# Axial attention: row units mixed one unit ahead of their values, next to the first channel block

**Profiler page.** How to read it: one execution, slowest core, us unless ns; L and a number is a source line. 1 busy time by engine, 2 the same in 40 slices (tenths; PEclk the granted TensorE clock), 3 DMA queues, 4 the chain that set the end, 5 groups by cost and what they waited for, 6 DMA issues and landing times.

```text
span 586.4 us, 12647 instructions; the slowest of 8 cores (560.7 to 586.4 us)
## 1 busy us (share of the span) xinstructions
PE 489.9 (84%) x4896; PEld 452.3 (77%) x4896; DVE 371.9 (63%) x851; ACT 234.9 (40%) x701; POOL 200.7 (34%) x197
## 2 busy tenths in 40 slices
PE   5889899989877968988888777897778889877797
PEld 4778788879767957877887777887677778877797
DVE  3779989999868744665565554465455546545532
ACT  4566667766647313333333123333123333331110
POOL 0736666666642422222222222222122222212231
PEclk9889999999988689898898889988798998888899
DMA  7979999997876254444455453433555344345554
GB/s 181 268 175 204 236 244 239 250 245 200 223 182 147 58 134 135 128 137 134 145 167 155 162 163 109 149 117 115 158 162 162 119 149 132 112 138 162 162 158 165
DMA packets 62682, 96.50 MB, mean 165 GB/s; under 512 B 6304, under 2 KB 43680, under 8 KB 62624
## 3 DMA queue, kind: packets, MB, share of 16 engines
q1 hardware_dynamic: 62624, 95.71, 58.9%
HBM read 76.81 MB, written 18.87 MB: 163 GB/s over the span
## 4 chain that ended last, share of the span: by engine, by line
PE 45%; DMA 35%; issue 6%; DVE 5%; POOL 4%; SPq 3%; ACT 1%; DVEq 0%; POOLq 0%; ACTq 0%
PE v_ps L369 29%; DMA y<-x_grp 24%; DMA x_turned<-x_pix 7%; PE y_ps L352 6%; PE score_bank L340 5%; POOL x_lo L665 4%; DVE y L597 3%; PE v_ps L352 2%; PE y_ps L312 2%; SPq L243 2%; DMA x_turned_last<-x_pix 1%; DMA arrivals<-x_cols 1%; DMA small<-gamma 1%; DVE probs_turned_even L572 1%; SPq L230 1%
## 5 line engine op out<-in xcount | busy, mean ns | idle before, releaser
L369 PE MATMUL v_ps<-y_hi,wv_hi 128*128 128x384 f32 x384 | 146.6, 382 | 66.0 <-DVE y L597 66.0
L673 POOL TENSOR_TENSOR y_lo<-y,y_hi 128x384 fp32r<-128x384 f32 x96 | 95.5, 1004 | 288.1 <-ACT y_hi L484 286.1
L484 ACT CAST y_hi<-y 128x384 fp32r<-128x384 f32 x96 | 48.5, 512 | 247.6 <-PE v_ps L369 243.2
L369 PE MATMUL v_ps<-y_lo,wv_hi 128*128 128x384 f32 x384 | 140.0, 365 | 0.0
L369 PE MATMUL v_ps<-y_hi,wv_lo 128*128 128x384 f32 x384 | 139.7, 364 | 0.0
L369 PEld LDWEIGHTS v_ps<-y_hi,wv_hi 128*128 128x128 f32 x384 | 79.5, 207 | 77.2 <-DVE y L597 73.0
L590 DVE TENSOR_TENSOR y<-y_ps,y 128x384 f32<-128x384 f32 x96 | 76.6, 867 | 49.7 <-PE y_ps L352 49.6
L597 DVE SCALAR_TENSOR_TENSOR y<-v_ps,small,y 128x384 f32<-128x384 f32 x96 | 52.6, 610 | 86.0 <-DMA y<-x_grp 86.0
L572 DVE STREAM_TRANSPOSE probs_turned_even<-probs_even 32x128 f32<-32x128 f32 x315 | 94.5, 300 | 3.9
L352 PE MATMUL y_ps<-probs_turned_even,x_turned 96*64 96x96 f32 x1760 | 82.0, 250 | 0.6 <-DVE probs_turned_even L572 0.6
L352 PEld LDWEIGHTS y_ps<-probs_turned_even,x_turned 96*64 96x64 f32 x1760 | 75.1, 139 | 8.5 <-issue 7.5
(11 more groups left out here) (66 smaller groups left out, 616.3 us busy)
## 6 DMA issues: line engine op xcount, KB each, us to landing
x_turned<-x_pix SPq DMA_DIRECT2D x172, 192.0 KB, 5.8
y<-x_grp SPq DMA_DIRECT2D x24, 768.0 KB, 6.1
out<-y SPq DMA_DIRECT2D x46, 384.0 KB, 2.5
arrivals<-x_cols SPq DMA_DIRECT2D x47, 192.0 KB, 6.3
qk<-x_cols SPq DMA_DIRECT2D x28, 192.0 KB, 6.4
x_turned_last<-x_pix SPq DMA_DIRECT2D x20, 192.0 KB, 5.7
y<-x_cols SPq DMA_DIRECT2D x12, 192.0 KB, 7.5
qk_line<-x_cols SPq DMA_DIRECT2D x9, 192.0 KB, 6.7
```

The lines of the kernel that those rows point to most:

```text
L369: mm = pe.matmul(v_ps[m][:, 0:UP], w[:, k, m * P:(m + 1) * P], ys[:, k, :], start=(k == 0 and n == 0), stop=(k == KT - 1 and n == TERMS - 1))
L484: act.copy(y_hi[:, k, :], y[:, k, group(g)]).then_inc(y_hi_done, 1)
L673: pool.tensor_tensor(y_lo[:, k, :], y[:, k, group(g)], y_hi[:, k, :].bitcast(F32), ALU.subtract)\
```

**Timings so far.**

| | before |
|---|---|
| time, median of 2 runs | 586.66 us (582.2 to 591.12) |
| profiled execution | 588.26 us; span of its slowest core 586.4 us (cores 560.7 to 586.4) |
| PE busy / DVE / ACT / POOL | 489.9 / 371.9 / 234.9 / 200.7 us |
| granted TensorE clock, 80 to 120 us (columns) | 1.00, DMA 245 GB/s |
| granted TensorE clock, 380 to 420 us (rows) | 0.88, DMA 140 GB/s |
| first take_output of group 0 / of the group 20 steps later starts | 216.73 / 551.92 us |
| chain that ended last | values L369 29%, DMA y<-x_grp 24% |
| VectorE idle before take_output (L597), for y<-x_grp | 86.0 us |

**Computes.**

```python
q = einsum('bchw,oc->bohw', x, wq) + bq      # o = 64
k = einsum('bchw,oc->bohw', x, wk) + bk
v = einsum('bchw,oc->bohw', x, wv) + bv      # o = 512
att_h = softmax(einsum('bchw,bcgw->bwhg', q, k), axis=-1)
out_h = einsum('bcgw,bwhg->bchw', v, att_h)
att_w = softmax(einsum('bchw,bchg->bhwg', q, k), axis=-1)
out_w = einsum('bchg,bhwg->bchw', v, att_w)
return gamma * (out_h + out_w) + x
```

**Patch.** Row units are mixed one step later: unit COLS+g+1 in step g, after the first channel block and after the scores of unit COLS+g+2, where it was unit COLS+g+2 after the third block. Ahead of the values only one row unit is mixed, not two. On the queue, step g now holds the four turned lines of unit COLS+g+2, the stores of group g, and the residual of group g+1; the last turned line of a step no longer belongs to the unit after it. VectorE turns the probabilities ahead of take_output, and divides after the adds. Values, scores and mixes are the same in number.

```diff
-        place = [u % 2 if u <= COLS + 1 else 0 for u in range(UNITS)]
+        place = [u % 2 if u <= COLS else 0 for u in range(UNITS)]
@@ sync
-            for g in range(-2, ROWS):
-                for j in range(LINES):
-
-                    if g >= 0 and j == LINES - 1:
-                        for m in range(KT):
-                            if m % 2 == 1 or g == ROWS - 1:
-                                ms = slice(m, m + 1) if g == ROWS - 1 else slice(m - 1, m + 1)
-                                sp.wait_ge(out_done, g * KT + m + 1)
-                                sp.dma_start(out_blocks[:, ms, group(g)],
-                                             y[:, ms, group(g)]).then_inc(out_stored, 16)
-                    line = (COLS + g + 2) * LINES + j + TURNED
-                    if line < UNITS * LINES:
-                        load_turned(line)
-                    if g == 0 and j == 0:
-                        load_rest(0)
-                if 0 <= g < ROWS - 1:
+            for line in range(COLS * LINES + TURNED, (COLS + 2) * LINES):
+                load_turned(line)
+            for g in range(ROWS):
+                if COLS + g + 2 < UNITS:
+                    for j in range(LINES):
+                        load_turned((COLS + g + 2) * LINES + j)
+                if g == 0:
+                    load_rest(0)
+                for m in range(KT):
+                    if m % 2 == 1 or g == ROWS - 1:
+                        ms = slice(m, m + 1) if g == ROWS - 1 else slice(m - 1, m + 1)
+                        sp.wait_ge(out_done, g * KT + m + 1)
+                        sp.dma_start(out_blocks[:, ms, group(g)], y[:, ms, group(g)]).then_inc(out_stored, 16)
+                if g < ROWS - 1:
                     load_rest(g + 1)
@@ tensor
-            scores(COLS + 2)
-            for u in range(COLS, COLS + 2):
-                for j in range(LINES):
-                    mix(u, j)
+            for j in range(LINES):
+                mix(COLS, j)
             for g in range(ROWS - 1):
-                u = COLS + g + 2
+                u = COLS + g + 1
                 for k in range(KT):
                     for m in range(KT):
                         values(g, k, m)
-                    if k == 0 and u + 1 < UNITS:
-                        scores(u + 1)
-                    if k == 2 and u < UNITS:
+                    if k == 0:
+                        if u + 1 < UNITS:
+                            scores(u + 1)
                         for j in range(LINES):
                             mix(u, j)
@@ scalar
-            exps(COLS + 2)
             split_wv(KT - 1)
 ...
             for g in range(ROWS):
-                u = COLS + g + 2
+                u = COLS + g + 1
+                if u + 1 < UNITS:
+                    exps(u + 1)
                 for k in range(KT):
                     if g + 1 < ROWS:
                         split_y(g + 1, k)
-                    if k == 0 and u + 1 < UNITS:
-                        exps(u + 1)
@@ vector
-            row_max(COLS + 2)
+            for j in range(LINES):
+                add_row(W + j)
             turn(COLS + 1)
-            for j in range(LINES):
-                if j == 2:
-                    divide(COLS + 2)
-                add_row(W + j)
-            for j in range(LINES):
-                if j == 1:
-                    turn(COLS + 2)
-                add_row(W + LINES + j)
             dve.wait_ge(bias_done, 1)
             for g in range(ROWS):
-                u = COLS + g + 2
+                u = COLS + g + 1
                 if u + 1 < UNITS:
                     row_max(u + 1)
-                    divide(u + 1)
                 if u < UNITS:
                     for j in range(LINES):
                         add_row(u * LINES + j)
+                if u + 1 < UNITS:
+                    divide(u + 1)
+                    turn(u + 1)
                 for m in range(KT):
                     take_output(g, m)
-                if u + 1 < UNITS:
-                    turn(u + 1)
@@ gpsimd, split_y
                 if g == 0 and k == 1:
-                    pool.wait_ge(mix_done, (COLS + 2) * LINES)
+                    pool.wait_ge(mix_done, (COLS + 1) * LINES)
```

**Forecast.** In the row half a step was taken to end on the late residual load; 3.8 us less in each of 21 steps is 80 us, plus 5, less 3: 587 - 82 = 505 us, 8 times in 10 between 488 and 532.

**Effect.** Change in run time: -16.0%.

The changed kernel takes 491.75 us (median of 11 runs) against 586.55 us (10 runs): a ratio of 0.840, with a 95% interval of 0.835 to 0.844. The profiled execution's slowest core has a span of 485.2 us, where it was 586.4. In nearly all executions of the kernels of the first and the third experiment cores 4 to 7 had a lower granted clock (0.93 to 0.96 in the profiled ones) than cores 0 to 3, so no ratio is given for those two and cores 0 to 3 are read beside their medians; the middle of these four is 574.0 us before and 482.0 us after the change.

A forecast was written before the change was run, and what follows sets the result against it.

The forecast's parts named there:

- What bounds a step: Row half: a step ends on the late residual load, with TensorE standing 66.0 us; the change takes it off the path.
- Which part of the change does it: Row half: mixing after the first block and queueing only turned lines free by then bring the residual load forward.
- The length of a step: Row half: TensorE's matmuls, scores and mix make 11.9 us, with hand-overs 12.5 to 13; 13 taken, from 16.8.
- hand-overs: Row-half step: allowance on top of TensorE's 11.9 us of work, bringing it to 12.5 to 13 us.
- Crowding: Transfers that now lie closer together: 3 us taken off the gain.
- The ends: First step and the turn from columns to rows give some 5 us more; the last two steps give nothing.
- The way to the other side: Row half: denser matmuls at 4.21 us for twelve make a step about 20 us, kernel some 650; slower 0.02.

The follow-up runs named there:

- the first: Kernel before, with only the next group's residual load issued ahead of the step's last turned line, right behind the stores; 502.0 us.
- the third experiment: Changed kernel, with each group's residual load issued behind the first turned line of its step, mix still early; 501.76 us.

**Why the prediction was right, and where it was too careful.**

The main cause, outright: in the kernel before, the residual load of each group was issued so late that TensorE stood 2.99 us in each of 20 steps until VectorE could free its banks, and did the rest of the step in 1.76 us more, at a mean granted clock of 0.91. With that load moved alone in the old kernel, mix and lookahead untouched, a step fell from 16.76 to 12.05 us and the span of cores 0 to 3 from 574.0 to 486.2 us in the middle; the changed kernel has 482.0. With the load put late again in the changed kernel, the time rose from 491.75 to 525.63 us.

- What bounds a step. The prediction held that a step ends on the late residual load and that the change takes it off the path. This was right: between group 0 and group 20 the chain of the changed kernel holds TensorE almost alone, and these 20 steps give 95.4 of the 101.2 us by which the span fell.
- Which part of the change does it. The prediction named both the mix after the first block and the queue, and each suffices nearly alone. With the queue mended alone a step is 12.05 us; with the rest of the change but the load at its old place in the queue, behind one turned line, 12.23 us; with both, 12.01 us. Once the load is early, the lookahead of one unit and all else in the change buy 0.04 us a step.
- The length of a step. It was put at 11.9 us of work and raised to 13 us for hand-overs. This is the term that was mis-sized: the measured step is 8.54 + 0.68 + 2.79 = 12.01 us, with TensorE busy in all of it, so that of the allowance of 1.1 us only 0.1 was needed. Over 20 steps the miss is 20 us. The forecast had 80 us for the steps and 5 for the ends, less 3 for crowding, 82 in all; the two profiled executions give 95.4 and 5.8, so 101.2 us. The medians lie 94.8 us apart, and 491.75 us is 13 us under the forecast of 505, near the lower end of its range of 488 to 532.
- Crowding. 3 us were taken off for transfers that lie closer together. The residual load went from 6.1 to 7.1 us in the middle on the slowest core of each kernel, and from 5.7 to 6.0 us over the eight cores, but off the path: it is needed 10.6 us into a step. The prediction had it issued at 1.5 us and landed at 6 to 8 us. It is issued at 1.8 us and lands at 7.1 to 8.0 us on seven cores, as forecast, and at 9.1 us on the slowest.
- The ends. The first step and the turn from columns to rows were to give 5 us; the stretch up to group 0 gave 7.5 us. The last steps were to give nothing and took 1.7 us more: the last unit is now mixed a step later, so that one more mix, of 2.79 us, falls behind group 20.
- The way to the other side. It was that denser matmuls would run at the slow pace, 4.21 us for twelve. The opposite happened: with no stall, the granted clock rose from 0.91 to 1.00 over the steps. Two single steps of the kernel before show what the clock is worth there: with about 2.9 us idle in each, the one at a granted clock of 0.81 took 18.12 us, the one at 1.00 took 15.21 us. The prediction read 4.21 us for twelve matmuls as the pace after a stall and set 2.39 us of another step against it. Both stand behind a stall, of 4.26 and of 2.94 us, the first at a granted clock of 0.50 (1.2 GHz) and the second at 1.00 (2.4 GHz), so a stall did not bring the lower clock each time. The Trainium skill, "TensorE: Matmul & The Clock Gate", section "HAM oscillation — how this bites in real kernels", tells of a matmul kernel in which a wait on a transfer between groups of matmuls makes the next group start at the low rate. The trace agrees for the stall of 4.26 us and not for the one of 2.94 us in the next step.
- The Trainium skill, "TensorE: Matmul & The Clock Gate", section "Part 1: The HAM clock gate", advises to budget 1.95 GHz for dense matmuls that last on all cores. An estimate by that figure, at one column a cycle, is 384 / 1.95 = 197 ns for a matmul of 384 columns, 9.5 us for 48. In the profiled execution of the changed kernel TensorE was busy from 221 to 437 us without a gap on all eight cores, at a granted clock of 1.00, and 48 took 8.54 us, so for this execution the measurement decides against the figure.

Cores 0 to 3 of the old kernel with the load moved alone have spans of 486.2 us in the middle, those of the changed one 482.0. The 20 steps hold the difference: 243.7 against 239.7 us. More than half of it is the first step, 13.2 to 14.3 us against 11.5, behind one stall of 3.2 to 4.6 us. The stretch before is 3 us longer and the one behind 3 us shorter, but the first of these two differences is within the spread of the cores (206.2 to 214.4 against 200.9 to 209.3 us). Left open: why a stall of about 2.9 us is followed by the lower clock in most steps and not in all.

**What to carry to other kernels.**

When all transfers share one queue, a load is issued when the slowest wait ahead of it ends, not when its own data and place are ready: look for the queue row that stands right ahead of the transfer on the chain. Moving one issue line was worth nearly the whole of a change that reordered five engines (16.76 to 12.05 us a step against 12.01). Count a stall on TensorE at more than its idle time, here 1.4 times where the stalls came to 1 us a step and 1.6 times where they came to 3 us; and when the stall goes and one engine is left with everything ready, add its rows and leave out the allowance.

**What was not expected of the hardware.**

The lower clock did not follow every stall, and seldom the short ones. On the slowest core of the kernel before, TensorE stalled 21 times for VectorE between 217 and 553 us, for 1.8 to 5.5 us. After 18 of these stalls the next twelve matmuls were slower than at the full clock; after three, of 1.84, 2.73 and 2.94 us, they were not. In the changed kernel with the load behind all four turned lines, core 0 stalled 20 times for 0.2 to 1.9 us. After 18 of these the twelve ran at the full clock, and the two exceptions stand behind stalls of 1.84 and 1.88 us. Even so, 1.01 us of idle time a step made the step 1.44 us longer than 12.01 there; in the kernel before it was 4.75 us for 2.99.

Heavier traffic hardly slowed the residual load. The bandwidth over the steps rose from 142 to 198 GB/s, and the middle of the eight cores' medians for this load of 768 KB from 5.7 to 6.0 us; with the load moved alone in the old kernel it was 5.8 us, at 199 GB/s on core 1. On one core of the changed kernel it took 7.3 us between 230 and 450 us, up to 9.2, and there the slack is only 1.5 us; why this core is slower than its neighbours at the same bandwidth (198 GB/s on all eight) is not shown.
